# Order of a projection and of older transposes on TensorE in a windowed attention network

## The diff under test

k comes directly behind q in TensorE's order, ahead of the transposes PT of the older probabilities. On ScalarE the square of k is put ahead of the copy of PT. The slots of the ring follow from the order, by the same program and the same HOLD. Nothing else differs.

```diff
-STEP = ("q", "PT", "k", "qT", "W", "O", "kT", "mean", "y", "v", "var", "S", "h")
+STEP = ("q", "k", "PT", "qT", "W", "O", "kT", "mean", "y", "v", "var", "S", "h")
...
                 for i in range(LAST):
                     each(lambda n: square(0, n), tile_at(i, "q"))
+                    each(lambda n: square(1, n), tile_at(i, "k"))
                     each(prob_columns, tile_at(i, "PT"))
-                    each(lambda n: square(1, n), tile_at(i, "k"))
                     each(q_columns, tile_at(i, "qT"))
                     each(exponentials, tile_at(i - 1, "S"))
```

## The program it belongs to

```python
qkv = x @ Wqkv
q, k, v = jnp.split(qkv, 3, -1)
q = l2norm(q) * qs
k = l2norm(k) * ksc
q = q * cos * scale + rotate_half(q) * sin * scale
k = k * cos * inv + rotate_half(k) * sin * inv
sim = jnp.einsum('bhwie,bhwje->bhwij', bq, bk2) * QK_SCALE
sim = jnp.where(mask, -jnp.finfo(sim.dtype).max, sim)
attn = jax.nn.softmax(sim, -1)
out = jnp.einsum('bhwij,bhwje->bhwie', attn, bv2)
return out @ Wo
```

## Where the time went without the edit

| | |
|---|---|
| median of 3 runs | 1878.12 us (1871.99 to 1879.15) |
| profiled execution, time | 1873.4 us |
| profiled execution, span | 1871.6 us |
| TensorE matmul (PE) busy | 1712.8 us (92%) |
| VectorE (DVE) busy | 1417.4 us (76%) |
| ScalarE (ACT) busy | 1040.4 us (56%) |
| GpSimd (POOL) busy | 1157.9 us (62%) |

### Profiler output for the unedited kernel

How to read it: one execution, slowest core, us unless ns; L and a number is a source line. 1 busy time by engine, 2 the same in 40 slices (tenths; PEclk the granted TensorE clock), 3 DMA queues, 4 the chain that set the end, 5 groups by cost and what they waited for, 6 DMA issues and landing times. The chain is left out here.

```text
span 1871.6 us, 66310 instructions
## 1 busy us (share of the span) xinstructions
PE 1712.8 (92%) x29548; PEld 1049.7 (56%) x29548; DVE 1417.4 (76%) x1486; ACT 1040.4 (56%) x1357; POOL 1157.9 (62%) x578
## 2 busy tenths in 40 slices
PE   5766699999999999999999999999998999999996
PEld 3543356565555666555565656556665566665652
DVE  3996497877778787688787887778878788777842
ACT  2222365565575566465576557556656556655653
POOL 4784686656567566567566667666666666656631
PEclk9987699999999999999999999999999999999998
DMA  4000021211222122212122221112221211221110
GB/s 146 1 0 1 17 65 42 53 53 46 78 64 65 36 53 54 84 53 62 52 54 54 84 61 53 53 43 87 62 60 53 53 37 52 64 64 46 47 50 23
DMA packets 75888, 99.48 MB, mean 53 GB/s; under 512 B 22486, under 2 KB 35540, under 8 KB 75476
## 3 DMA queue, kind: packets, MB, share of 16 engines
q1 hardware_dynamic: 74916, 94.91, 18.6%
q10 hardware_dynamic: 688, 0.33, 0.1%
HBM read 18.64 MB, written 1.05 MB: 11 GB/s over the span
## 5 line engine op out<-in xcount | busy, mean ns | idle before, releaser
L667 POOL TENSOR_TENSOR rot<-rot 128x1024 f32<-128x1024 f32 x192 | 453.1, 2368 | 308.7 <-DVE rot L822 307.9
L673 POOL TENSOR_TENSOR rot<-rot,rsqrt 128x1024 f32<-128x1024 f32 x192 | 363.6, 1915 | 258.7 <-ACT rsqrt L718 258.7
L934 PE MATMUL ring<-w_qkv,xsA 128*128 128x512 f32 x768 | 372.7, 608 | 7.9 <-PEq L150 4.5
L709 ACT ACTIVATE squares<-ring 128x1024 f32<-128x1024 f32 x192 | 197.0, 1027 | 215.7 <-PE ring L934 215.5
L819 DVE TENSOR_TENSOR rot<-ring,rope_layer 128x1024 f32<-128x1024 f32 x192 | 234.9, 1224 | 96.2 <-ACT squares L709 82.6
L837 DVE TENSOR_REDUCE nmax_l<-ring 128x16 f32<-128x1024 f32 x96 | 117.2, 1221 | 168.5 <-PE ring L960 168.5
L822 DVE TENSOR_TENSOR rot<-ring,rope_layer 128x1024 f32<-128x1024 f32 x192 | 233.2, 1215 | 0.0
L948 PE MATMUL ring<-ident,rot 128*128 128x128 f32 x1536 | 208.9, 279 | 16.3 <-POOL rot L673 6.5
L830 DVE TENSOR_REDUCE ss<-squares 128x16 f32<-128x1024 f32 x192 | 220.4, 1189 | 0.2 <-issue 0.2
L978 PEld LDWEIGHTS ring<-pT,v_win 64*64 64x64 f32 x9216 | 192.5, 136 | 45.1 <-issue 45.0
L978 PE MATMUL ring<-pT,v_win 64*64 64x32 f32 x9216 | 205.1, 221 | 13.1 <-issue 13.1
(11 more groups left out here) (122 smaller groups left out, 2520.6 us busy)
## 6 DMA issues: line engine op xcount, KB each, us to landing
v_win<-v_tok SPq DMA_DIRECT2D x384, 128.0 KB, 2.4
v_win<-v_tok SPq DMA_DIRECT2D x384, 64.0 KB, 2.1
w_qkv<-in_L_ffn_Wqkv SPq DMA_DIRECT2D x18, 512.0 KB, 6.8
w_o<-in_L_ffn_Wo SPq DMA_DIRECT2D x24, 128.0 KB, 3.2
w<-in_L_ffn_W SPq DMA_DIRECT2D x6, 341.0 KB
xin<-in_L_attn_x SPq DMA_DIRECT2D x4, 256.0 KB, 4.8
rope<-in_rope SPq DMA_DIRECT2D x1, 1024.0 KB, 7.0
out<-e_rows SPq DMA_DIRECT2D x4, 256.0 KB, 2.3
```

Source lines behind the costliest of these rows:

```text
L667: nc.gpsimd.tensor_tensor(rot[:, x, n % 2, :], rot[:, x, n % 2, :], rot2[:, x, :], ALU.add).then_inc(rot_ready[x], 1)
L673: nc.gpsimd.tensor_tensor(hv, hv, yv[:, x * HEADS:(x + 1) * HEADS, None].broadcast_to([P, HEADS, DH]), ALU.mult).then_inc(unit_ready[x], 1)
L709: nc.scalar.activation(sqr[:, x, :], unit("qk"[x], n), ACT.Square).then_inc(sq_ready[x], 1)
L934: m = nc.tensor.matmul(ps[:, h * GT:(h + 1) * GT], c.xsA[:, tile_col(n):tile_col(n) + P], wt.qkv[:, layer % 2, f:f + GT], start=True, stop ...
```

## Expected

TensorE was taken to set the pace, with no work added or removed. To the time before, 72 stalls of 0.37 us added 27 us, less 2 us absorbed, giving 1903 us, between 1877 and 1916.

## On the chip

The kernel now needs 5.3% more time.

| | before | after |
|---|---|---|
| median | 1877.97 us (1871.99 to 1879.15) | 1973.61 us (1971.83 to 1989.66) |
| profiled execution: time, span | 1873.4 us, 1871.6 us | 1989.66 us, 1987.8 us |
| TensorE matmul busy | 1712.8 us (92%) | 1767.4 us (89%) |

The ratio is 1.053, with a 95% interval of 1.048 to 1.058: some 96 us slower, more than the range of the forecast allowed. The profiled execution is the slowest of its four, so sums over its trace are a little above what the median lost.

A forecast was written before the change was run, and what follows sets the result against it.

The forecast's parts named there:

- TensorE sets the pace, and an earlier k gains nothing: Later slices: TensorE nine tenths busy, waits 5.4 us; k's rotation starts 0.24 us earlier at best, worth nearly nothing.
- the 2 us taken off for that: Later in the tile: existing waits might absorb a few us of the stall, so 2 us came off the sum.
- The copy of PT becomes the last thing that O waits for, by 0.37 us in an ordinary tile: Ordinary tile: ScalarE's copy of PT follows k's square, so O starts near 14.87 instead of 14.50.
- W hides the wait in every fourth tile, and the new slots bring no wait: Every fourth tile: W between qT and O covers the 0.37 us stall; ring slots dealt anew add no wait.
- The sum is tiles times wait, 27 us: Whole kernel: the 72 tiles without W each lose 0.37 us at O, 27 us in all.
- The strongest way to more: TensorE's restarts after the stall: each costs 0.15 us beyond the copy, for 1914 us; no separate chance given.

## Afterwards

### Why the prediction was wrong: the wait was right, what it set off was not in the sum

**The measured outcome and its cause.** The change made the kernel 5.3% slower (4.8 to 5.8), 96 us. The cause is that the transposes PT come behind k, so that ScalarE's copy of them ends about 0.3 us after TensorE asks for it. With q and k still side by side but PT ahead of both, the kernel took 0.994 of the time before (0.992 to 0.996). Of the 108.9 us that the six layers lost in the profiled execution, 29.7 are seen waits for the copy, 27.1 are longer holes inside the attention output O, where TensorE waits for its next instructions, and 50.6 are more busy time for the same matmuls, up to 41 of it because the granted clock stood at 0.50 for 99.0 us and not 17.1. This execution was the slowest of its four. With the same waits, but ScalarE's old order or the old slots of the ring, the clock stood at 0.50 for 61.4 and 75.1 us, so the clock's part is at most 22, 29 or 41 us, by the trace that is taken.

**TensorE sets the pace, and an earlier k gains nothing.** Right. All other gaps of TensorE together came out 1.5 us larger after the change, and nothing was absorbed; the 2 us taken off for that were wrong, if small.

**The copy of PT becomes the last thing that O waits for, by 0.37 us in an ordinary tile.** Right, in mechanism and size: the gap is 0.35 us and an undisturbed step grew by 0.41 us, which over 72 tiles is 30 us against the 27 forecast. The copy is late since PT is complete 1.7 us later; giving ScalarE its old order back changed nothing (ratio 1.055 against 1.053).

**W hides the wait in every fourth tile, and the new slots bring no wait.** The first half is wrong. The output projection W is dealt the slot that PT has just used, before the change as after it, so W now waits for the same copy, 6.9 us in 23 tiles; those steps grew by 0.56 us each, 13 us in all. The forecast followed kT and the next k through the slots, and not W. That the new slots bring no wait holds: with every unit in its old slot the change still took 1.047 of the time before (1.043 to 1.051), with the same waits.

**The sum is tiles times wait, 27 us.** This is the step that failed: it put at nothing what a wait sets off behind it. The direct part came to 30 + 13 = 43 us, the whole to more than twice that. Each wait did two more things:

- *It took TensorE's lead in instructions.* At one matmul of the program, TensorE ran out of instructions for 0.70 us before and for 1.73 us after. The holes stand at the same places of the program in both traces, 256 instructions apart, each with its packet of 16 KB in the instruction queue; the packet came 0.1 us ahead of O's start before and 1.1 us behind it after. With PT ahead of q and k, its copy back earlier than ever, the packet came 1.4 us ahead at the same places and one hole of 0.4 us was left. That the instructions behind a wait are not asked for while the wait lasts is the reading that fits this; what triggers a request was not measured by itself. The Trainium skill, "Runtime: NRT & Kernel Launch", section "Instruction fetch mechanics", says that instructions come in 16 KiB blocks of 256 and that crossing a border is mostly hidden. The trace agrees on the block, and most borders cost nothing here either: 217 such packets in the six layers against 54 gaps over 0.15 us that no other engine ended (45 before). Within the bursts of small matmuls it does not agree, with 36.9 us of holes in O alone after and 9.7 before.
- *Wait and hole together let the clock fall.* 0.35 us of waiting, 1.7 us of work and a hole of 1.73 us were followed by a granted clock of 0.50, the 1.2 GHz level, for nearly 7 us, in which the transposes kT took 1.97 us and not 1.09. The 0.70 us hole before left it at 1.00. Over the trace, 15 of the 17 holes of 1.6 us or more in O were followed by 0.50, and 3 of 15 such holes in S, which no wait for the copy precedes; that both are needed is read from this and was not tested alone.

That both follow the wait is shown by two runs. Delaying the copy in the old order and the old slots, by squaring k first on ScalarE, brought 95 us of waits and with them 85.3 us of half clock, and holes of 1.5 to 2.9 us in O at the old places. With kT moved ahead of O in the changed kernel the waits stayed (26 us), but the clock hardly fell (6.8 us at half) and the kernel took 1.010 of the time before; that move gives 1.8% by itself in the kernel before, so there the swap costs 2.9%. With kT there the traces show 15.0 us more of holes in O for the swap, against 27.1 with kT in its old place, 16.9 us more of busy time against 50.6, and no more half clock (6.8 us with the swap, 13.7 without). No run takes holes and clock apart.

**The strongest way to more was too small.** The forecast allowed 0.15 us for each restart, 1914 us at the top. In ordinary tiles the restart cost was really 0.06 us (0.41 less 0.35). Gaps of TensorE inside O and S that no other engine ended ("issue" in front of L978 and L960), 42 us, stood in the waits of the kernel before, and the forecast gave them no price.

### What to carry to other kernels

A new wait on the engine that sets the pace costs more than its length where short instructions follow it directly: here 29.7 us of seen waits became 96 us in the median and 109 in the profiled execution. Read the "issue" gaps of the kernel before ahead of pricing a wait, and see whether they lie in bursts of small matmuls; then put the wait where long instructions or other work come before the burst. When units are reordered, check for each the time from its end to its first reader, and with a ring of four slots also who takes the slot next: the unit made later, PT, had two new waiters, one by data and one by slot.

### What the runs showed of the hardware

TensorE ran out of instructions at borders of 256 instructions, within bursts of some 128 small matmuls in 2 us, for 0.3 to 2.3 us each. The holes were longer where TensorE had been held by a semaphore just before: the packet then came 1.1 us behind the burst's start (median), against 0.1 us ahead where it was not held, and 1.4 us ahead with the copy back earlier still. Each hole ended 2.3 to 3.0 us after its packet. A longer wait did not make it worse: behind waits of 0.35 us O had 21 holes, 36.9 us, and half clock was 99.0 us; behind waits of 1.2 us it was 15 holes, 28.2 us, and 85.3 us. Half clock itself varied from 61 to 99 us over the traces of three kernels with the same waits of 0.35 us. The Trainium skill, "TensorE: Matmul & The Clock Gate", section "Part 1: The HAM clock gate", has two levels of the clock, 1.2 and 2.4 GHz; the rows here show 1.00 and 0.50 in whole stretches, which agrees, and they show the lower one after a hole of 1.73 us.
